# Graph attention on one core: a quarter of each tile's probabilities turned by crossbar DMA instead of on TensorE

### What does this kernel compute?

```python
def reference(x, adj, W, b):              # x (4096, 128) f32, adj (4096, 4096) int32
    hw = x[None, :, :] * W[:, None, :]
    e = jnp.einsum('knd,md->knm', hw, x) + b[:, None, None]
    e = jax.nn.leaky_relu(e, negative_slope=0.2)
    alpha = jnp.where(adj == 1, e[0], -9e15)
    alpha = jnp.where(adj == 2, e[1], alpha)
    ...
    alpha = jax.nn.softmax(alpha, axis=-1)
    y = x + alpha @ x
    return layernorm(y, axis=-1)          # eps 1e-5, no scale or shift
```

### What does the change do?

Units 0 and 1 of each tile (the first 1024 columns) no longer go through TensorE's transposes. ScalarE writes their exponentials into two PSUM banks, which the transposes of the other units also use; it writes the fp16 high part and VectorE the fp16 low part, both untransposed, into SBUF, and two crossbar DMA transposes per tile turn them. TensorE multiplies the turned parts last. The row maximum is written by the masking operation itself and eps is added on VectorE, both formerly GpSimd's. Rows are no longer interleaved in pairs between tiles, so GpSimd reads adj in order. The adjacency is loaded in four pieces per tile, and the programs of PE, ACT and DVE are written out in full instead of looping.

```diff
+TURNED = 2
+UNITS_T = UNITS - TURNED
...
-    x_rows = x_d.rearrange("(a p b) d -> p a b d", p=P, b=2)
-    adj_rows = adj_d.rearrange("(a p b) m -> b p a m", p=P, b=2)
-    out_rows = out_d.rearrange("(a p b) d -> b p a d", p=P, b=2)
+    x_rows = x_d.rearrange("(t p) d -> p t d", p=P)
+    adj_tiles = adj_d.rearrange("(t p) m -> p t m", p=P)
+    out_tiles = out_d.rearrange("(t p) d -> p t d", p=P)
...
+        turn_hi = sb("turn_hi", [P, 2, HALF], f16)
+        turn_lo = sb("turn_lo", [P, 2, HALF], f16)
+        turned_hi = sb("turned_hi", [P, 2, HALF // P, P], f16)
+        turned_lo = sb("turned_lo", [P, 2, HALF // P, P], f16)
...
+        turn_ps = work_ps[:, 1:3, :].rearrange("p a b -> p (a b)")
...
+        def wait_mixed(eng, i, t):
+
+            if t >= 4:
+                eng.wait_ge(mixed, UNITS * i + t - 3)
+            elif not first(i):
+                eng.wait_ge(mixed, UNITS * i - UNITS + (t + 5 if t < 2 else t + 1))
...
+        def written_out(pair, drained=2):
+
+            for j in range(PAIRS + drained):
                 pair(j)
...
+        TURN_EXP_LAG = T_LAG
+        TURN_HIGH_LAG = T_LAG + 1
+        TURN_LOW_LAG = T_LAG + 2
+        TURN_MIX_LAG = MIX_LAG + UNITS - 1
+        Y_LAG = TURN_MIX_LAG + TURNED
+        OFFSET_LAG = Y_LAG + 9
...
+            def load_adj(i, s, c):
+                cols = slice(HALF * c, HALF * c + HALF)
+                sp.dma_start(adj[:, s, cols], adj_tiles[:, bass.ds(i, 1), cols])\
+                    .then_inc(adj_loaded[s][c], 16)
+
+            def turn(i, s):
+                if not first(i, 2):
+                    sp.wait_ge(mixed, UNITS * i - UNITS)
+                    settled(sp)
+                sp.wait_ge(turn_high_ready, i + 1)
+                settled(sp)
+                sp.dma_start_transpose(turned_hi[:, s, :, :], turn_hi[:, s, :]).then_inc(high_turned[s], 16)
+                sp.wait_ge(turn_low_ready, i + 1)
+                settled(sp)
+                sp.dma_start_transpose(turned_lo[:, s, :, :], turn_lo[:, s, :]).then_inc(low_turned[s], 16)
...
+                    for c in range(QUARTERS):
+                        if exists(i + 2):
+                            sp.wait_ge(mask_ready, QUARTERS * i + c + 1)
+                            settled(sp)
+                            load_adj(i + 2, s, c)
+                        if c == 1 and exists(i - 2):
+                            turn(i - 2, s)
...
-                if first(i, 2) and c < 2:
-                    pool.wait_ge(adj_begun[s], 16)
-                elif c == 0 or first(i, 2):
-                    pool.wait_ge(adj_loaded[s], 8 * (i - s) + 16)
+                pool.wait_ge(adj_loaded[s][c], 8 * (i - s) + 16)
                 if not first(i, 2):
                     pool.wait_ge(masked_ready, QUARTERS * i - 2 * QUARTERS + c + 1)
                 settled(pool)
-                nc.gpsimd.tensor_scalar(in_blocks(mask[:, s, cols]), in_rows(adj[:, s, cols]), -1.0, BIG,
+                nc.gpsimd.tensor_scalar(mask[:, s, cols], adj[:, s, cols], -1.0, BIG,
                                         ALU.add, ALU.mult).then_inc(mask_ready, 1)
...
-                pool.wait_ge(var_ready, i + 1)
-                settled(pool)
-                nc.gpsimd.tensor_scalar(var_eps[:, s:s + 1], mean_var[:, s, 1:2], EPS, None,
-                                        ALU.add).then_inc(eps_added, 1)
                 pool.wait_ge(eps_added, i + 1)
                 nc.gpsimd.tensor_tensor(rstd[:, s:s + 1], var_eps[:, s:s + 1], minus_half[:, :],
                                         ALU.pow).then_inc(rstd_ready, 1)
...
-            def keep_max(i, s):
-                pool.wait_ge(masked_ready, QUARTERS * i + QUARTERS)
-                settled(pool)
-                nc.gpsimd.tensor_copy(row_max[:, bass.ds(i, 1)],
-                                      chunk_max[:, s, QUARTERS - 1:QUARTERS]).then_inc(max_kept, 1)
...
                 off, g = back_t(j, r, T_LAG)
                 i = 2 * j + off
-                if not exists(i):
-                    return
-                if first(i) and g in (0, 2):
-                    pe.wait_ge(xT_split, 3 + g // 2)
-                    pe.wait_ge(xwT_split, 3 + g // 2)
+                if not exists(i) or g < TURNED:
+                    return
+                t = g - TURNED
+                if first(i) and t in (0, 2):
+                    pe.wait_ge(xT_split, 3 + t // 2)
+                    pe.wait_ge(xwT_split, 3 + t // 2)
                 if g % 2 == 0:
-                    pe.wait_ge(probs_ready, QUARTERS * i + g // 2 + 1)
-                if g >= 3 or not first(i):
-                    pe.wait_ge(low_ready, UNITS * i + g - (2 if g >= 3 else 4 if g == 2 else 1))
+                    pe.wait_ge(probs_ready, (QUARTERS - 1) * i + g // 2)
+                if t == 1:
+
+                    pe.wait_ge(turn_low_ready, i + 1)
+                elif t >= 3 or (t == 0 and not first(i)):
+                    pe.wait_ge(low_ready, UNITS_T * i + t - 2)
                 for k in range(BLOCKS):
                     m = g * BANK + k * P
-                    last = nc.tensor.transpose(trans_ps[:, g % 3, P * k:P * k + P], probs[:, off % 2, m:m + P],
+                    last = nc.tensor.transpose(trans_ps[:, t % 3, P * k:P * k + P], probs[:, off % 2, m:m + P],
                                                ident[:, :])
                 last.then_inc(transposed, 1)
...
+                if exists(i) and g >= TURNED:
+                    if g == TURNED and not first(i):
                         pe.wait_ge(y_ready, i)
-                    mix_unit(i, 0)
-                mix_unit(i, g)
+                    mix_unit(i, g)
+                off, g = back_t(j, r, TURN_MIX_LAG)
+                i = 2 * j + off
+                if exists(i) and g < TURNED:
+                    mix_turned(i, off % 2, g)
...
+            def mix_turned(i, s, g):
+                if first(i) and g == 0:
+                    pe.wait_ge(xparts_ready, 1)
+                if g == 0:
+                    pe.wait_ge(high_turned[s], 8 * (i - s) + 16)
+                    pe.wait_ge(low_turned[s], 8 * (i - s) + 16)
+                for k in range(BLOCKS):
+                    m = g * BLOCKS + k
+                    last = mix_block(m, turned_hi[:, s, m, :], turned_lo[:, s, m, :],
+                                     False, g == TURNED - 1 and k == BLOCKS - 1)
+                last.then_inc(mixed, 1)
...
+                off, u = back_0(j, r, EXP_LAG)
+                i = 2 * j + off
+                if u % 2 or u == 0 or not exists(i):
+                    return
+                c, s = u // 2, off % 2
+                wait_leaky(i, c)
+                part = probs[:, s, HALF * c:HALF * c + HALF]
+                nc.scalar.activation(part, part, ACT.Exp, bias=shift[:, s:s + 1],
+                                     scale=1.0 / SCORE_SCALE).then_inc(probs_ready, 1)
+
+            def wait_leaky(i, c):
...
+            def do_turn_exp(j, r):
+
+                off, u = back_t(j, r, TURN_EXP_LAG)
+                i = 2 * j + off
+                if u or not exists(i):
+                    return
+                s = off % 2
+                wait_leaky(i, 0)
+                if first(i):
+                    act.wait_ge(xT_split, QUARTERS)
+                    act.wait_ge(xwT_split, QUARTERS)
+                else:
+                    act.wait_ge(low_ready, UNITS_T * i)
+                nc.scalar.activation(turn_ps, probs[:, s, 0:HALF], ACT.Exp, bias=shift[:, s:s + 1],
+                                     scale=1.0 / SCORE_SCALE).then_inc(turn_exp_ready, 1)
+
+            def do_turn_high(j, r):
+                off, u = back_t(j, r, TURN_HIGH_LAG)
+                i = 2 * j + off
+                if u or not exists(i):
+                    return
+                s = off % 2
+                act.wait_ge(turn_exp_ready, i + 1)
+                if not first(i, 2):
+                    act.wait_ge(high_turned[s], 8 * (i - s))
+                    act.wait_ge(turn_low_ready, i - 1)
+                nc.scalar.activation(turn_hi[:, s, :], turn_ps, ACT.Copy,
+                                     scale=PROB_SCALE).then_inc(turn_high_ready, 1)
...
+                    do_turn_exp(j, r)
+                    do_turn_high(j, r)
                     do_norm(j, r)
...
+            def do_turn_low(j, r):
+
+                off, u = back_t(j, r, TURN_LOW_LAG)
+                i = 2 * j + off
+                if u or not exists(i):
+                    return
+                s = off % 2
+                dve.wait_ge(turn_high_ready, i + 1)
+                if not first(i, 2):
+                    dve.wait_ge(low_turned[s], 8 * (i - s))
+                nc.vector.scalar_tensor_tensor(out=turn_lo[:, s, :], in0=turn_ps, scalar=PROB_SCALE,
+                                               in1=turn_hi[:, s, :], op0=ALU.mult, op1=ALU.subtract)\
+                    .then_inc(turn_low_ready, 1)
...
+            def max_of(i, s, c):
+
```

(127 more changed lines are left out.)

16 lines of the change are left out of this document (1 added, 15 removed).

### What does the profiler show before the change?

The page is one execution under the profiler, slowest core; times in us unless marked ns, Lnnn a source line. Parts: engine busy times, 40 slices in busy tenths (PEclk is TensorE's granted clock), DMA queues, the critical chain, the costliest instruction groups (busy, mean ns, idle before and its releaser), DMA issues.

```text
span 481.1 us, 12945 instructions
## 1 busy us (share of the span) xinstructions
PE 464.2 (96%) x3891; PEld 359.5 (75%) x3891; DVE 434.5 (90%) x859; ACT 438.5 (91%) x558; POOL 394.5 (82%) x327
## 2 busy tenths in 40 slices
PE   6889999999999999999999999999999999999984
PEld 5457777777777777777777777777777777777773
DVE  5989999999999999999999999999999999999984
ACT  5898999999999999999999999999999999999991
POOL 1768888988888898888889888888988888898720
PEclk9999999999999999999999999999999999999998
DMA  7954423344443334444333444333444433340000
GB/s 255 408 211 177 166 81 138 158 180 174 180 150 104 133 158 180 174 180 144 105 132 163 180 174 180 138 113 127 168 179 175 180 136 108 132 169 5 2 7 21
DMA packets 12304, 71.51 MB, mean 149 GB/s; under 512 B 1792, under 2 KB 7936, under 8 KB 7936
## 3 DMA queue, kind: packets, MB, share of 16 engines
q1 hardware_dynamic: 11616, 71.31, 39.5%
q10 hardware_dynamic: 672, 0.00, 0.1%
HBM read 69.21 MB, written 2.10 MB: 148 GB/s over the span
## 4 chain that ended last, share of the span: by engine, by line
PE 86%; DVE 7%; issue 3%; POOL 1%; ACT 1%; DMA 1%; POOLq 0%; DVEq 0%; ACTq 0%
PE work_ps L548 22%; PE work_ps L521 21%; PE work_ps L550 11%; PE score_ps L470 10%; PE score_ps L479 10%; PE score_ps L471 10%; DVE probT_lo L830 2%; DVE probs L877 2%; POOL probs L368 1%; DMA x<-in_x 1%; DVE xwT_lo L786 1%; DVE xT_lo L777 1%; DVE probs L845 1%; DVE xparts L794 0%; ACT xwT_hi L627 0%
## 5 line engine op out<-in xcount | busy, mean ns | idle before, releaser
L368 POOL TENSOR_TENSOR probs<-probs,relu 128x1024 f32<-128x1024 f32 x93 | 220.3, 2368 | 45.6 <-ACT relu L679 44.7
L548 PE MATMUL work_ps<-xparts,probT_hi 128*128 128x257 f16 x1024 | 196.0, 274 | 1.4 <-DVE y L937 0.6
L830 DVE SCALAR_TENSOR_TENSOR probT_lo<-work_ps,probT_hi 128x512 f16<-128x512 f32 x256 | 174.5, 682 | 23.8 <-ACT probT_hi L716 23.2
L550 PE MATMUL work_ps<-xparts,probT_lo 128*128 128x129 f16 x1024 | 184.0, 218 | 0.0
L716 ACT ACTIVATE probT_hi<-work_ps 128x512 f16<-128x512 f32 x256 | 152.4, 596 | 27.7 <-PE work_ps L521 11.1
L521 PEld LDWEIGHTS work_ps<-ident,probs 128*128 128x128 f32 x1024 | 126.7, 140 | 48.6 <-issue 1.6
L362 POOL TENSOR_SCALAR mask<-adj 128x1024 bf16<-128x1024 int32 x128 | 149.3, 1167 | 14.8 <-DMA adj<-in_adj 12.5
L521 PE MATMUL work_ps<-ident,probs 128*128 128x128 f32 x1024 | 153.4, 273 | 1.0 <-DVE probT_lo L830 1.0
L705 ACT ACTIVATE probs<-probs,shift 128x1024 f32<-128x1024 f32 x128 | 146.4, 1144 | 0.1
L679 ACT ACTIVATE relu<-probs,relu_bias 128x1024 f32<-128x1024 f32 x124 | 141.8, 1144 | 0.0
L877 DVE CUSTOM_DVE_ANT_0 probs<-score_ps,mask,chunk_max 128x1024 f32<-128x1024 f32 x93 | 118.6, 1275 | 8.1 <-issue 8.0
(11 more groups left out here) (67 smaller groups left out, 195.1 us busy)
## 6 DMA issues: line engine op xcount, KB each, us to landing
adj<-in_adj SPq DMA_DIRECT2D x30, 2048.0 KB, 7.3
adj<-in_adj SPq DMA_DIRECT2D x4, 1024.0 KB, 12.9
x<-in_x SPq DMA_DIRECT2D x4, 512.0 KB, 8.5
out<-normed SPq DMA_DIRECT2D x32, 64.0 KB, 1.5
w_col<-in_L_gnn_W ACTq DMA_DIRECT2D x1, 2.0 KB, 4.6
b_all<-in_L_gnn_b ACTq DMA_DIRECT2D x1, 2.0 KB, 6.6
```

The source lines that it names most:

```text
L368: nc.gpsimd.tensor_tensor(part, part, relu[:, c % 2, :], ALU.add).then_inc(leaky_ready, 1)
L548: nc.tensor.matmul(mixed_ps[:, 0:2 * D + 1], hi, xparts[:, m, 0:2 * D + 1], start=(m == 0), stop=False, skip_group_check=True)
L550: last = nc.tensor.matmul(mixed_ps[:, D:2 * D + 1], lo, xparts[:, m, D:2 * D + 1], start=False, stop=(m == TILES - 1), skip_group_check=True)
L830: nc.vector.scalar_tensor_tensor(out=probT_lo[:, g % 4, :], in0=trans_ps[:, g % 3, :], scalar=PROB_SCALE, in1=probT_hi[:, g % 4, :], op0=A ...
```

### How fast was the old version?

| | |
|---|---|
| median of 3 runs | 482.97 us (482.79 to 483.24) |
| profiled execution | 482.95 us, span 481.1 us |
| PE busy | 464.2 us (96% of the span) |
| ScalarE (ACT) busy | 438.5 us (91%) |
| VectorE (DVE) busy | 434.5 us (90%) |
| GpSimd (POOL) busy | 394.5 us (82%) |
| chain that ended last | PE 86%, DVE 7%, issue 3% |
| DMA | 71.51 MB, 149 GB/s over the span |

### Faster or slower?

The kernel now needs 5.8% more time.

The kernel after takes 511.09 us (median of 4 runs, 510.06 to 511.78), the kernel before 482.96 us. The ratio is 1.058, with a 95% interval of 1.0561 to 1.0599: slower by 28.1 us. The profiled execution has a span of 509.8 us against 481.1.

A forecast was written before the change was run, and what follows sets the result against it. VectorE's idling on the chain through ScalarE and two PSUM banks was to bound each tile: 13.0 less 0.35 plus 2.5 gives 15.15 us, not 14.05; 32 us over about 29 tiles plus about 1 makes 516 us, range 486 to 526.

The forecast's parts named there:

- TensorE's gain would be hidden: TensorE, per tile: 8 of 32 transposes go, at most 1.2 us, and this gain vanishes behind VectorE's idle time.
- The chain: ScalarE's relu, two exponentials and high part, from VectorE's masking to the turned low part: 3 x 1.04 + 1.13 + 0.24 = 4.5 us.
- hand-overs: Two passes between engines within the path from masking to turned low part, about 0.12 us each.
- VectorE's idle time: VectorE before the turned low part: only 0.68 + 1.28 us of own work there, so about 2.5 us idle per tile.
- VectorE's own work: VectorE per steady tile: 13.0 us of work, less some 0.35 as operations pack more closely.
- closer packing: VectorE's operations per tile sit more tightly together, taking some 0.35 us off its 13.0 us.
- The evictions: VectorE's work hardly changes: two evictions of 0.68 us become one of twice the width.
- Start and end: First tile's wait for all set-up splits and one more step at the end: about 1 us together.
- The strongest way to the other side: Chain absorbed, TensorE paces with 0.9 to 1.2 us less per tile, VectorE near 13.3: 461 us; chance of faster 0.18.

### Why was the prediction right, and which terms were off?

The forecast was 516 us, within 486 to 526; measured are 511.1 us against 483.0 before.

**The main cause.** The kernel became 28.1 us slower mainly because, in every steady tile, VectorE idles 2.40 us until ScalarE has worked through four wide operations in a row: relu, turned exponential, the third chunk's exponential, turned high part. Only then can VectorE take the turned low part from PSUM, and TensorE needs that before it can use the PSUM bank again. With the third exponential moved behind the high part, and nothing else, the wait fell to 1.47 us, the tile from 14.70 to 14.11 us and the time from 511.1 to 490.7 us: 20.4 of the 28.1 us went with that one change of order. Of the 17.9 us that the steady tiles had lost, 16.1 came back; of the 7.0 us of span that stayed, 5.1 lie in the first three tiles.

**TensorE's gain would be hidden: right.** The prediction took at most 1.2 us of transposes per tile off TensorE and said that this would not show. The transposes take 24 x 22.5 / 148 = 3.6 us per tile instead of 4.8, so the size was right too. TensorE is busy for 13.72 us of a 14.70 us tile and waits 0.85 us for the turned low part. Before, it was busy for all of 14.05 us.

**The chain: right, a little too long.** The prediction added up ScalarE's relu, the two exponentials, the high part and two hand-overs between the engines, from VectorE's masking of the next tile's second chunk to the turned low part. Predicted were 4.5 us, measured are 4.21. The high part of 1024 columns took 1.00 us instead of 1.13, and the hand-overs 0.03 to 0.04 us instead of 0.12 each. VectorE's idle time was put at 2.5 us and is 2.40.

**VectorE's own work: mis-sized.** It was taken as 12.65 us per tile and is 12.24. The last chunk's addition took 1.79 us before and 1.22 after, 0.57 us less, and the prediction had left it alone. Before, it ran beside a GpSimd mask operation; after, GpSimd is idle for all but its last 0.12 us. Without the addition the work fell by 0.23 us, where the prediction had put 0.35 for closer packing, a figure that it took from no row. The evictions changed as little as forecast: the turned low part takes 1.22 us, the two halves that it replaces took 2 x 0.68. The work and the idle time of 2.40 us together make the tile 14.70 us instead of the predicted 15.15.

**Start and end: mis-sized.** Over the whole run the prediction had 32 us from steady tiles and 1 us from start and end. Measured are 17.9 us over 27 steady tiles (27 x 0.65, and one tile 0.35 us longer), 8.8 us before them and 2.0 us behind. The steady tiles were put 14 us too high and the two ends 10 us too low. The two errors work against each other, and that the forecast of 516 us lies within 5 us of 511.1 is in part luck.

What the 8.8 us in the start consist of is only partly seen in the trace. TensorE waited 4.2 us for x instead of 2.5, and VectorE waited 2.0 us for the first turned high part. The reciprocal also stands one step later in the list of steps (MIX_LAG + 9 instead of MIX_LAG + 8), which costs an eighth of a tile, 14.70 / 8 = 1.8 us, by an estimate. And TensorE's granted clock was 0.90 from 33 to 50 us and 0.89 from 66 to 81.6 us, where the kernel before had 1.00. Both dips came after TensorE had waited for the turned low part, 2.44 us up to 33.85 and 2.05 us up to 67.18 (windows of the kernel after; the 0.50 before the DMA share is the granted clock, the lower of its two levels, 1.2 GHz):

```profile
34.00:36.00 2.00, 2.00 (x7) 1.22 (x8) 1.96 (x4) 1.06 (x3) 1.85 (x1) 0.50 0.75 229
68.00:70.00 2.00, 2.00 (x9) 1.24 (x7) 1.93 (x7) 1.63 (x2) 2.00 (x2) 0.50 0.83 192
```

So the same wait seems to have cost clock as well, but it does not always: with the two crossbar transposes replaced by plain copies the first of these waits was as long, the clock stayed at 1.00 until 50 us, and the second turned low part came 1.4 us earlier. Of the four executions of the kernel after, the two with a mean granted clock of 0.995 took 510.06 and 510.88 us, the two with 0.988 took 511.30 and 511.78, so the higher clock went with about 1 us less. The rest of the start, 5.1 us that the third exponential's move did not give back, was not isolated by a run. The adjacency in four pieces, the rows in plain order and the small operations taken off GpSimd were not tested in the kernel after either.

**The strongest way to the other side** was that the chain is absorbed and TensorE keeps the pace, for 461 us. Nothing absorbed it. Filling VectorE's gap with the fourth chunk's masking brought the kernel after to 499.6 us and no further, since that masking then waited 1.74 us for scores that TensorE had not yet computed. A further swap on ScalarE, meant to put the relu behind the turned high part as well, left the relu inside the chain and took 506.2 us. No order that was run beat the kernel before.

**What it was not.** With the crossbar transposes replaced by plain copies the kernel took 509.4 us, with the same tile of 14.70 us. With nothing but the programs of TensorE, ScalarE and VectorE written out in full, the kernel before took 482.9 us, unchanged. The Trainium skill, in "Advanced Engine Details and Errata", section "X-Bar Transpose (TRN2)", says that transposing DMAs are as fast as regular ones. By the time from issue to landing this trace agrees, 5.0 and 4.5 us (medians of the two transposes) against 4.6 us for each plain copy; by the share of time in which the DMA engines are busy it does not, 0.75 at 180 GB/s against 0.58 at 181 GB/s. Neither showed in the time.

### What carries over to other kernels?

When work is taken off the busiest engine, follow the new buffer through each engine's program order and add up the operations between the event that opens it and the one that frees it; compare that with the work the waiting engine has in its own order for that time. The difference is idle time in every round of the loop, and it can exceed the gain although every compute engine does less. Before filling such a gap, ask what the moved operation itself needs: here the masking needed scores, and the third exponential, moved behind the high part, cost VectorE a wait of 0.23 us at the next hand-over.

### What did the runs show of the hardware?

VectorE's addition of two SBUF operands stands still for most of the time in which GpSimd's mask operation runs beside it. In the kernel before:

```profile
334.17 1.16 POOL L362 TENSOR_SCALAR mask<-adj 128x1024 bf16<-128x1024 int32 x1
334.61 1.79 DVE L890 TENSOR_TENSOR probs<-probs,relu 128x1024 f32<-128x1024 f32 x1
```

and in the kernel before with nothing changed but GpSimd reading the adjacency in order for the mask:

```profile
305.70 1.04 POOL L362 TENSOR_SCALAR mask<-adj 128x1024 bf16<-128x1024 int32 x1
...
306.29 1.52 DVE L890 TENSOR_TENSOR probs<-probs,relu 128x1024 f32<-128x1024 f32 x1
```

The overlap is 0.72 us in the first and 0.45 us in the second, and the addition is 0.58 and 0.31 us longer than the 1.21 us that it takes when GpSimd idles (at 40.47 us in the kernel before). The timelines of the two kernels have 56 such pairs, with overlaps from 0.38 to 0.74 us, and in every one the addition is longer by the overlap less 0.12 to 0.14 us. The relation is the same whether GpSimd reads interleaved or in order, so the reading pattern counts only by how long the mask operation lasts. GpSimd's operation keeps its length, 1.16 us in the line above and 1.13 us at 39.24 us in the same kernel, where no such addition ran beside it. VectorE's masking, with one operand in PSUM, takes 1.27 to 1.28 us beside GpSimd and the same when GpSimd idles (1.28 us at 29.07 us in the kernel after with the turned exponential and high part ahead of the relu).

Once in the kernel after, VectorE's addition came first and GpSimd's own addition of two SBUF operands came second:

```profile
43.56 1.22 DVE L980 TENSOR_TENSOR probs<-probs,relu 128x1024 f32<-128x1024 f32 x1
44.30 2.70 POOL L410 TENSOR_TENSOR probs<-probs,relu 128x1024 f32<-128x1024 f32 x1 [1.15 <-ACT relu L724]
```

Here the overlap is 0.48 us, VectorE keeps its 1.22 us, and GpSimd takes 2.70 us instead of the 2.37 that is its median.

The Trainium skill, in "SBUF — State Buffer", section "Who interferes with whom", says that a VectorE instruction with two SBUF inputs contends with a GpSimd instruction that reads SBUF, that one with at most one SBUF input does not (outside the two-port modes), and that whoever comes second is blocked in full. The trace agrees on which operations contend and that the second one pays; of each overlap 0.12 to 0.15 us was not lost.

In the kernel before, this slowdown was on an engine with slack: shortening it by 0.29 us per tile left the time at 482.87 us. In the kernel after, VectorE's work is part of the loop, so that its absence counts there follows from the loop; no run shows it by itself.
